# Attention heads of four query chunks run as one interleaved stream, with other loads first in stage 1

**Profiler page.** How to read it: one execution, slowest core, us unless ns; L and a number is a source line. 1 busy time by engine, 2 the same in 40 slices (tenths; PEclk the granted TensorE clock), 3 DMA queues, 4 the chain that set the end, 5 groups by cost and what they waited for, 6 DMA issues and landing times. The chain is left out here.

```text
span 2744.9 us, 40401 instructions; the slowest of 8 cores (2667.0 to 2744.9 us)
## 1 busy us (share of the span) xinstructions
PE 2216.4 (81%) x11303; PEld 1011.6 (37%) x11303; DVE 1262.0 (46%) x2858; ACT 859.8 (31%) x1312; POOL 631.1 (23%) x749
## 2 busy tenths in 40 slices
PE   0688799456788899997049899798999999999991
PEld 0233344123333333332024344343444444444440
DVE  1455576376665555544154334243343434343446
ACT  0122122145686798894001111111111111111110
POOL 0000000110010010000014344343433334333425
PEclk9899999778999999998569999999999999999995
DMA  9999997799999999959713835729344172544028
GB/s 171 153 143 144 147 147 100 105 117 125 147 114 138 140 112 135 133 62 155 148 32 55 264 75 137 209 48 261 85 132 156 41 245 82 207 126 162 18 100 284
DMA packets 138979, 367.52 MB, mean 134 GB/s; under 512 B 62929, under 2 KB 71377, under 8 KB 126994
## 3 DMA queue, kind: packets, MB, share of 16 engines
q0 software_dynamic: 101584, 287.18, 58.8%
q1 hardware_dynamic: 32578, 73.57, 9.5%
q10 hardware_dynamic: 4608, 4.20, 0.6%
HBM read 1012.68 MB, written 156.57 MB: 426 GB/s over the span
## 5 line engine op out<-in xcount | busy, mean ns | idle before, releaser
L682 ACT ACTIVATE p_sb<-sps 128x1024 bf16<-128x1024 f32 (+3 forms) x640 | 543.8, 894 | 226.8 <-PE sps L550 208.5
L1189 DVE SCALAR_TENSOR_TENSOR gp_sb<-th_sb,guP 128x256 bf16<-128x256 bf16 x429 | 180.6, 421 | 703.3 <-ACT th_sb L1082 703.3
L1082 ACT ACTIVATE th_sb<-guP 128x256 bf16<-128x256 f32 x429 | 164.8, 384 | 1059.6 <-PE guP L1032 1059.6
L1032 PE MATMUL guP<-kT_sb,hgT 128*128 128x512 bf16 x1872 | 449.1, 383 | 16.7 <-DMA kT_sb<-wtabs,wrow_i 14.7
L565 PE MATMUL aops<-p_sb,v_sb 128*128 128x512 bf16 (+3 forms) x1280 | 357.4, 363 | 85.5 <-DVE p_sb L711 56.7
L1032 PE MATMUL guP<-v_sb,hgT 128*128 128x512 bf16 x1560 | 374.1, 383 | 52.9 <-DMA v_sb<-wtabs,wrow_i 41.0
L550 PE MATMUL sps<-qz,kT_sb 128*128 128x512 bf16 (+3 forms) x1280 | 360.0, 365 | 61.5 <-DMA perm_sb<-trils 32.0
L140 POOL DMA_DIRECT2D wtabs<-wtab x231 | 121.9, 528 | 1040.2 <-DMA wtabs<-wtab 1039.5
L985 POOL DMA_INDIRECT kT_sb<-wtabs,wrow_i x228 | 226.1, 992 | 404.9 <-PE yP L1051 378.1
L1032 PEld LDWEIGHTS guP<-kT_sb,hgT 128*128 128x128 bf16 x1872 | 183.7, 99 | 244.4 <-issue 29.6
L985 POOL DMA_INDIRECT v_sb<-wtabs,wrow_i x190 | 188.4, 992 | 362.7 <-PE yP L1051 342.4
(11 more groups left out here) (162 smaller groups left out, 1721.2 us busy)
## 6 DMA issues: line engine op xcount, KB each, us to landing
wtabs<-wtab POOLq DMA_DIRECT2D x231, 512.0 KB
xbuf<-xk SPq DMA_DIRECT2D x32, 512.0 KB, 14.0
ys<-y_sb SPq DMA_DIRECT2D x39, 256.0 KB
kT_sb<-wtab POOLq DMA_DIRECT2D x6, 1536.0 KB, 32.0
xr<-xk SPq DMA_DIRECT2D x16, 512.0 KB, 7.9
x2s<-xr SPq DMA_DIRECT2D x16, 512.0 KB, 13.7
kT_sb<-x2s SPq DMA_DIRECT2D x16, 512.0 KB, 7.8
out<-kT_sb SPq DMA_DIRECT2D x16, 512.0 KB, 6.1
```

The source lines that it names most:

```text
L682: e.activation(p_sb[:, g % 4, :, c0:512], sps[g % 2][:, :].rearrange("p (a q) -> p a q", a=2)[:, :, c0:512], AF.Exp, scale=0.125).then_inc ...
L1032: ins = e.matmul(guP[n % 2][:, :], hgT[b % 2][:, dt, :], w_sl[s][:, dt * 512:(dt + 1) * 512], start=(dt == 0), stop=(dt == DT - 1))
L1082: e.activation(th_sb[:, :], guP[n % 2][:, 0:256], AF.Tanh, scale=0.5).then_inc(th_done, 1)
L1189: e.scalar_tensor_tensor(gp_sb[:, :], th_sb[:, :], 1.0, guP[n % 2][:, 0:256], ALU.add, ALU.mult).then_inc(gp_done, 1)
```

**Old kernel.**

| what | value |
|---|---|
| time, median of 3 runs | 2747.81 us (2743.7 to 2944.75) |
| the profiled execution | 2746.78 us, span 2744.9 us on the slowest core |
| spans of the 8 cores | 2667.0 to 2744.9 us |
| busy: PE, DVE, ACT, POOL | 2216.4 (81%), 1262.0 (46%), 859.8 (31%), 631.1 (23%) us |
| granted PE clock, this core's mean | 0.924 |
| reciprocals (L719), 64 | 214.5 us, 3352 ns each |
| score matmuls (L550), first and last start | 525.2 and 1267.0 us |

**Computes.**

```python
def _L0_attn_ref(x, w_qkv, b_qkv, w_out, b_out):      # 16 heads of 64, causal, rotary
    q, k, v = split(x @ w_qkv.T + b_qkv)
    scores = einsum('bhsd,bhtd->bhst', rope(q), rope(k)) / sqrt(64)
    attn = softmax(where(causal, scores, -inf))
    return einsum('bhst,bhtd->bhsd', attn, v) @ w_out.T + b_out
...
# x is (4, 4096, 1024); top 2 of 8 experts, expert width 2816
x = x + _L0_attn_ref(_layernorm(x), ...)
x = x + _L0_ffn_ref(_layernorm(x), ...)   # router, top 2, silu(gate) * up, down
```

**Modification.** The heads of all chunks become one list, HEADS. One long head of chunk 3 is followed by two short ones of chunk 0, then long heads alternate with chunk 1, then chunks 2 and 1 alternate. Queries go to four places of 512 columns, each head's 64 rows in a half whose other half is zero; one place is loaded per head. A finished head is copied from PSUM to SBUF (take_av), which frees the bank; the reciprocal and the product read the copy, and ScalarE no longer copies the spread reciprocals. Reciprocals, norms and routing steps are put where four groups in a row have no mask. In stage 1 the first four token tiles are first on SP's queue, GpSimd's weight loads wait for three of them, the constants rc_sb and trils are not waited for at the start of a stage, and later token loads, statistics and turns have other places. The cast pieces up to the end of attention are 186 instead of 198; the remaining ones go in stage 4, at up to six per block instead of two. Weight slots 0 to 4 of the first expert block may be loaded from 8, 4 and 2 heads before the end of attention, instead of from 2.

```diff
-CAST3 = 198
+CAST3 = 186
...
+        ORD = [0, 3, 1, 2]
+        HEADS = []
+        for r in range(8):
+            HEADS += [(3, r), (0, 2 * r), (0, 2 * r + 1)]
+        for r in range(8):
+            HEADS += [(3, 8 + r), (1, r)]
+        for r in range(8):
+            HEADS += [(2, r), (1, 8 + r)]
+        HEADS += [(2, 8 + r) for r in range(8)]
+        NX = len(HEADS)
+        SLOT = [2 * (h % 2) + sum(i % 2 == h % 2 for _, i in HEADS[:x]) % 2 for x, (_, h) in enumerate(HEADS)]
+        BEFORE = [max([y for y in range(x) if SLOT[y] == SLOT[x]], default=None) for x in range(NX)]
+        NUSE = [SLOT[:x + 1].count(SLOT[x]) for x in range(NX)]
+        xq = E(nc.sbuf_tensor("xq", [128, 3 * D], F32))
+        qz = xq[:, 0:1024].bitcast(BF16).rearrange("p (a q) -> p a q", a=4)
+        rb = xq[:, 2048:2560].bitcast(BF16).rearrange("p (a q) -> p a q", a=2)
+        masks_sb = xq[:, 2560:2688].bitcast(BF16).rearrange("p (a q) -> p a q", a=2)
+        sel_sb = xq[:, 2688:2816].bitcast(BF16).rearrange("p (a q) -> p a q", a=2)
+        qz0, ca_in = sem("qz0"), sem("ca_in")
+        q_in = [sem(f"q_in{s}") for s in range(4)]
+        def load_q(e, x):
+            j, h = HEADS[x]
+            po = 64 * (h % 2)
+            e.dma_start(qz[po:po + 64, SLOT[x], :], qT_s[h // 2, po:po + 64, j * 512:(j + 1) * 512]).then_inc(q_in[SLOT[x]], 16)
...
+            STAT_AT = [{(12 if c == 0 else 4 if c < 4 else 2) + t: t for t in range(4)} for c in range(NCH)]
+            NORM_AT = [{(16 if c == 0 else 8 if c < 4 else 6) + 2 * t: t for t in range(4)} for c in range(NCH)]
+            TURN_AT = [{li + 1: t for li, t in NORM_AT[c].items()} for c in range(NCH)]
...
             def sync1(e):
-                e.dma_start(idb_sb[:], idb_d[:, :]).then_inc(c_in, 16)
                 for t in range(4):
-                    e.dma_start(xbuf[:, t, :], xk_d[t * 128:(t + 1) * 128, :]).then_inc(x_in[t], 16)
+                    e.dma_start(xbuf[t], xk_d[t * 128:(t + 1) * 128, :]).then_inc(x0_in[t], 16)
+                e.dma_start(idb_sb[:], idb_d[:, :]).then_inc(id_in, 16)
                 e.dma_start(perm_sb[:], perm_d[:, :]).then_inc(c_in, 16)
                 e.dma_start(bq_sb[:], bq_d[:, :]).then_inc(c_in, 16)
                 e.dma_start(bk_sb[:], bk_d[:, :]).then_inc(c_in, 16)
-                e.dma_start(rc_sb[:], rc_d[:, :]).then_inc(c_in, 16)
                 for c in range(NCH):
-                    if c > 0:
-                        for t in range(4):
-                            n = 4 * c + t
-                            e.wait_ge(ln_rdy, n - 3)
-                            e.dma_start(xbuf[:, t, :], xk_d[n * 128:(n + 1) * 128, :]).then_inc(x_in[t], 16)
                     if c >= 2:
                         e.wait_ge(u_done, U0[c - 2] + NR[c - 2])
                     e.dma_start(cosS[c % 2][:, :], cosK_d[:, c * 512:(c + 1) * 512]).then_inc(tab_in[c % 2], 16)
                     e.dma_start(sinS[c % 2][:, :], sinK_d[:, c * 512:(c + 1) * 512]).then_inc(tab_in[c % 2], 16)
+                    if c + 1 < NCH:
+                        for t in range(4):
+                            load_x(e, c + 1, t)
+                e.dma_start(rc_sb[:], rc_d[:, :]).then_inc(rc_in, 16)
+                e.wait_ge(ln_rdy, NT)
+                e.dma_start(masks_sb, masks_d[:, :, :]).then_inc(ca_in, 16)
+                e.dma_start(sel_sb, sel0_d[:, :, :]).then_inc(ca_in, 16)
+                e.wait_ge(qz0, 3)
+                e.wait_ge(q_out[0], 256)
+                e.wait_ge(q_out[1], 256)
+                for x in range(4):
+                    load_q(e, x)
             def pool1(e):
+                for t in range(3):
+                    e.wait_ge(x0_in[t], 16)
                 e.dma_start(wk_sb[:], wkT_d[:, :, :]).then_inc(wk_in, 16)
...
-                e.wait_ge(c_in, 80)
+                e.wait_ge(id_in, 16)
                 for t in range(4):
                     turn(t)
+                e.wait_ge(c_in, 48)
...
+            MSK = [kp >= 4 * j for x, j, h, kp in WHERE]
+            NMSK = [sum(MSK[:g + 1]) for g in range(NG)]
+            free = [not m for m in MSK]
+            def window(g):
+                while g + 4 <= NG and not all(free[g:g + 4]):
+                    g += 1
+                for i in range(g, min(g + 4, NG)):
+                    free[i] = False
+                return g
+            INV_AT = {window(G0[x + 1] + 4): x for x in range(NX - 1)}
+            EV_AT = {G0[x + 1] + 2: x for x in range(NX - 1)}
+            BC_AT = {g + 4: x for g, x in INV_AT.items()}
+            MUL = {x: g for g, x in BC_AT.items()}
+            STEP_AT, CHOOSE_AT, WEIGH_AT, RANK_AT, PLACE_AT = {}, {}, {}, {}, {}
+            g = 0
+            for k in range(3):
+                g = max(g, MUL[XL[ORD[k]]] + 2)
+                for s in range(NSTEP - 1):
+                    if s in P_AT and P_AT[s] % 2 == 1:
+                        g = window(g)
+                        STEP_AT[g] = (k, s)
+                        g += 4
+                    else:
+                        STEP_AT[g] = (k, s)
+                        g += 2
+                g = window(g)
+                CHOOSE_AT[g] = k
+                WEIGH_AT[g + 3] = k
+                RANK_AT[g + 4] = k
+                g = window(g + 6)
+                PLACE_AT[g] = k
+                g += 4
+            assert g < NG
+            NORM2_AT = {g: 4 * k + P_AT[s] // 2 for g, (k, s) in STEP_AT.items() if s in P_AT and P_AT[s] % 2 == 1}
+            LOAD_AT = {G0[BEFORE[x] + 1]: x for x in range(4, NX)}
...
+                for g in range(NG):
+                    if g in LOAD_AT:
+                        x = LOAD_AT[g]
+                        e.wait_ge(s_mm, G0[BEFORE[x] + 1])
+                        load_q(e, x)
+                    if g - 6 in NORM2_AT:
+                        store_tile(e, NORM2_AT[g - 6])
+                    if g - 18 in NORM2_AT and NORM2_AT[g - 18] + 2 < OT:
+                        load_x(e, NORM2_AT[g - 18] + 2)
+                    if g - 3 in PLACE_AT:
+                        store_w(e, PLACE_AT[g - 3])
...
-                e.wait_ge(s_mm, HB[NJ - 1] + 14 * NPR[NJ - 1])
-                e.wait_ge(t_mm, NSTEP * (NJ - 2) + 14)
+                e.wait_ge(t_mm, NSTEP + 14)
                 for s in range(NS):
-                    if s == 5:
-                        e.wait_ge(s_mm, NG)
+                    if s in (0, 3, 4, 5):
+                        e.wait_ge(s_mm, G0[NX - {0: 8, 3: 4, 4: 2, 5: 0}[s]])
...
-                    if kp == 0 and hg >= 2:
-                        e.wait_ge(ao_done, hg - 1)
+                    if kp == 0 and x >= 2:
+                        e.wait_ge(av_ev, x - 1)
...
-                e.wait_ge(qz0, 2)
-                e.wait_ge(rcs0, 1)
-                e.wait_ge(ca_in, 48)
+                e.wait_ge(qz0, 3)
+                e.wait_ge(ca_in, 32)
                 for g in range(NG + LAG):
                     if g < NG:
                         scores(g)
                     if g >= LAG:
                         values(g - LAG)
-                    if g < NG:
-                        j, h, kp = WHERE[g]
-                        hg = 16 * j + h
-                        if kp == 1 and 2 <= hg <= 16:
-                            spread(hg - 2)
-                        if j > 0 and kp == 6:
-                            spread(hg - 1)
-                        if j > 0 and kp in (3, 6):
-                            s = 2 * (h - 1) + kp // 6
-                            if 0 <= s < 20:
-                                tail_step(j - 1, s)
-                            if s == 26:
-                                tail_step(j - 1, 20)
-                spread(63)
+                    if g in BC_AT:
+                        spread(BC_AT[g])
+                    if g in STEP_AT:
+                        tail_step(*STEP_AT[g])
+                    if g in RANK_AT:
+                        rank(RANK_AT[g])
+                spread(NX - 1)
...
-                def take_bc(hg):
-                    e.wait_ge(bc_mm, hg + 1)
-                    if hg > 0:
-                        e.wait_ge(ao_done, hg)
-                    e.activation(bc_sb[0:64, :], bcps[0:64, :], AF.Copy).then_inc(bc_ev, 1)
...
+                def take_av(x):
+                    e.wait_ge(av_mm, G0[x + 1])
+                    if x >= 3:
+                        e.wait_ge(ao_done, x - 2)
+                    e.tensor_copy(ao_sb[x % 3][0:65, :], aops[x % 2][0:65, :]).then_inc(av_ev, 1)
+                def invert(x):
+                    e.wait_ge(av_ev, x + 1)
+                    if x >= 2:
+                        e.wait_ge(bc_mm, x - 1)
                     with nc.allow_low_precision(reason="softmax denominator reciprocal cast to bf16 for the selector broadcast matmul"):
-                        e.reciprocal(rcs[0:1, :], aops[hg % 2][64:65, :]).then_inc(rc_done, 1)
-                def normalise(hg):
-                    j, h = hg // 16, hg % 16
```

(122 more changed lines are left out.)

291 lines of the change are left out of this document (123 added, 168 removed).

**Forecast.** Up to about 1357 us, GpSimd's DMA queue of casts and slot loads was taken to set the end, ahead of TensorE with ScalarE. Sum: 2748 - 121 - 10 + 5 = 2622; predicted 2620 us, range 2565 to 2680.

**After the run.** New time over old: 0.9885, so faster.

The change made the kernel a little faster: 2715.62 us median (2711.24 to 2867.8) against 2751.42 us before, a ratio of 0.9885 with a 95% interval of 0.9842 to 0.9929, some 31 us. The profiled execution took 2711.24 us, its span is 2709.4 us on the slowest core, core 5, as before.

A forecast was written before the change was run, and what follows sets the result against it.

The forecast's parts named there:

- The start of TensorE: Stage 1: TensorE's first turn waits 61.7 us for constants behind the weights; tokens first should give 25 us back.
- 32.0 us for trils: Start of attention: the 32.0 us wait for trils goes.
- Attention, 630 us expected from 750: Attention: without short-head stalls and their low clock, 640 exponentials need 593 us; 630 us taken instead of some 750.
- masks, tails and mixed heads: Attention: the allowance on top of 593 us for 640 exponentials, bringing the stage to 630 us.
- The rate of 54: Late in attention before the change: 54 exponentials pass in 50 us at clock 1.00, so 640 need 593 us.
- The second chain cannot follow so far, and so it sets the end.: GpSimd's DMA queue, casts then eleven slot loads, finishes near 1236 instead of 1357 us, after attention's end near 1100: 121 us gained.
- The 10 us by overlap of the last tail steps: Behind attention: perhaps 10 us more gained by overlap of the last tail steps.
- The casts moved into the first expert blocks meet a queue that is mostly free there; I count no more than 5 us.: First expert blocks: the moved casts meet a mostly free queue and cost no more than 5 us.
- The strongest other side: VectorE holds back masks and banks, attention stays near 750 us, moved casts delay first expert's switches: 2760 us; no separate chance.

The follow-up runs named there:

- all four losses undone: Changed kernel with later turns in stage 1, 198 casts at the old pace, slot loads let go late, tail step before reciprocal: 2687.2 and 2676.6 us, about 0.975.
- the later turns: Changed kernel with each stage 1 turn three units after its normalise (two in 16-unit chunks, one in chunk 0) instead of one: ratio 0.9808 to the kernel before.
- the four kernels with either pace: Four kernels with the casts' old pace after attention, expert stage 1228.5 to 1253.3 us, and four with the new pace, 1260.2 to 1271.8 us.
- the exchanged order: Changed kernel with the tail step ahead of the reciprocal on VectorE where both stand at one group: ratio 0.9846 to the kernel before.

**Why the prediction was wrong.**

The direction was right, the size was not: 2620 us was forecast and 2715.6 measured, some 31 us of gain by the ratio where the prediction's sum had 126. Of what is missing, 71 us lie ahead of the first expert matmul, which came at 1350 us where the sum wanted 1279 (131 us earlier than the 1410 of before), and 24 us behind it, in the expert stage.

The main cause of the measured outcome is this: attention, the stage that the change was made for, hardly got shorter (733.6 us instead of 741.5, where 630 were expected), so the gain that is left is nearly that of the start. The kernel before, with only its first waits and loads changed (tokens first, nobody waiting for the constants and trils), already ran at 0.991 of the time before, against 0.9885 for the whole change. The interleaved stream, the earlier slot loads and the moved casts together brought the first expert block another 25 us forward (1350.3 instead of 1375.2 us), and the moved casts cost the expert stage about as much: it grew from 1243.2 to 1271.8 us, and with the casts put back it was 1246.9 us.

Point by point:

- **The start of TensorE, 25 us expected back out of a 61.7 us wait, plus 32.0 us for trils.** 57 expected, 33 measured at the first score. The two waits did go: with them alone removed the first score came 50 us earlier. The other change in stage 1 took part of it back. It puts each turn one unit behind VectorE's normalise, and TensorE waits for it 13 times, 56.0 us in all. With the turns two or three units behind, the first score came 23 us earlier and the kernel ran at 0.981 of the time before. The prediction read the loads and passed over where the turns stand.
- **Attention, 630 us expected from 750: 593 us for 640 exponentials at 54 in 50 us, and 37 us for "masks, tails and mixed heads".** This is the step that failed most: 733.6 us. The rate was right for stretches without tails (the stream has 53, from its first slice, where the order of before had 37 to 39 instructions, copies among them). The 37 us is the term that was mis-sized. At 53 in 50 us, 640 exponentials need 604 us, so 130 us are left for all the rest.

  The rate of 54 had been read where TensorE was already busy for 47.9 of 50 us and almost no tail work stood (2.2 and 0.5 us of it in the two stretches), while the matmuls of the three tails alone keep TensorE busy for 66.6 us before and 72.6 us in the stream. On top of this TensorE stood idle 56 us ahead of tail matmuls in the stream, 34 us of it for hT copies and 19 us for token tiles, and not at all before. 73 and 56 make up the 130 us, as read from core 5; since TensorE had 7 of 50 us free in the stretches without tails, this is an account and not a proof that each microsecond of tail work lengthened the stage. The rates suggest that density matters too: the last tail of before, spread over long heads from 1000 to 1200 us, let 201 exponentials pass in 200 us, the first two of the stream 133 and 125 in 150 us each (650 to 800 and 850 to 1000 us).

  Three parts were tried apart: without the early slot loads, which delay the token tiles that the last tail waits for, attention took 710.0 us; with the hT copies no longer behind a 3.34 us reciprocal on VectorE 722.3 us; with the casts put back, and so the slot loads later, 721.3 us. All together they gave 711.0 us, so the three overlap and come to some 23 us; the other 107 us were not moved by any run.
- **"The second chain cannot follow so far, and so it sets the end."** It did not. GpSimd had its casts done and waited 101.6 us for heads to end before it might load slots 3 to 10. The slot loads ended near 1290 us, not at 1236, because attention ended at 1221 and the last six slots overlay what attention reads. A limit of the kind was met only where the slot loads were let go late and so stood close together: with that alone the last score came 25 us earlier and the first expert block 3, with all four losses undone 38 and 6 us earlier, with TensorE 73.3 us idle for token tiles behind the slot loads (46.3 us in the changed kernel, 65.0 us before). With the slot loads early, an attention that ended 19 us sooner (the later turns) still brought the expert block 22 us forward. The 10 us by overlap of the last tail steps did not show: from the slot loads' end to the first expert matmul core 5 took some 57 us before and 60 us after.
- **"The casts moved into the first expert blocks meet a queue that is mostly free there; I count no more than 5 us."** 25 to 29 us measured in single traces, 21 us between the means of the four kernels with either pace. The DMA engines had been busy for only 0.20 and 0.28 of their time from 1400 to 1500 us, but up to six casts per block of some 30 us filled them: 0.99 and 1.00 in the same stretch after the change, with about 10 us from one cast's issue to its landing and two in flight. Two things then held back the gathers of expert weights. GpSimd waits for the second cast back before it issues the next, and the gathers stand behind these waits in the same instruction stream (6 to 13 us after every two or three gathers from 1463 to 1546 us, where each had followed the last after 1.7 us); and once issued they share full engines with the casts. The first switch was done 195 us after the first expert matmul instead of 170. Which of the two costs more no run separates. The prediction looked at how busy the engines were, and neither at what the casts would add at six per block nor at whose order the work joined.
- **The strongest other side**, that VectorE holds back attention so that it stays near 750 us, and the moved casts delay the first switches, had both mechanisms. Attention did stay near there, and of the waits of TensorE for VectorE the hT copies cost 34 us. But the first expert matmul came 60 us earlier all the same, so the end was not the 2760 us of that side.

Open: how far the tails' own matmuls and how far their hand-overs between TensorE and VectorE lengthened attention, whether tails spread more thinly would give it back, and whether the later turns and the exchanged order with early slot loads, or fewer casts before the end of attention with the old pace after it, would let the shorter attention reach the end. None of these was run.

**What to carry to other kernels.**

Work moved into a stage where the DMA engines are idle can fill them, and can stand in the way of what its queue must issue next: multiply one piece's time by the pieces per block, and ask whose order it joins and what each issue waits for, before reading the old busy share as room. A rate read from a stretch holds for the work of that stretch alone, so ask what stood there (here hardly any tail step, on a TensorE busy for 48 of 50 us). Work taken out of one place in a stream and packed densely into another (the tail steps here) has to be priced at its new density, and a consumer set one unit behind its producer on another engine may wait nearly each time, as the turns did 13 times here. When several losses lie ahead of one shared chain, as here the slot loads, undo them singly to see each, and together to see how much of their sum reaches the end: here 22, 24, 11 and 25 us by stage became 6 us at the first expert block and 18 us behind it.

**What the runs showed of the hardware.**

Large loads hold up small ones on another queue. Token tiles of 512 KB on SP's queue (xq<-xk) had 12.8 us from issue to landing at the median in the kernel with the reciprocal behind the tail step, but the one that was issued with three slot loads of 1.5 MB in flight took 41.6 us. The longer waits of VectorE behind attention (up to 42.3 us) hold a store of the buffer as well as the load. The Trainium skill, "Trainium Kernel Development and Optimization", section Key Constraints, says that DMAs issued from the SP, ACT and POOL queues "all run on the same 16 DMA engines and interleave"; the runs agree, since letting the slot loads go later took every wait for a token tile out of attention and made its length the same on eight cores to 0.7 us.

TensorE's granted clock followed the density of its work. It was 0.73 in the stretch from 550 to 600 us before the change, with 29.43 of 50 us busy, and 1.00 in the same stretch of the stream, with 42.76 busy. With TensorE idle, from 1260 to 1290 us in the changed kernel, it was 0.50. 1.00 is the level of 2.4 GHz and 0.50 that of 1.2 GHz, and the means between are mixtures of the two. The Trainium skill, "TensorE: Matmul & The Clock Gate", section Part 1: The HAM clock gate, puts it so: "the default state is throttled, and activity releases the throttle"; the trace agrees.
